# Cross-attention with six context places, probability and z transposes inside the scores, and a last product by halves

## What was changed

It makes these edits. The ring of raw context places has six places instead of four, and `xa` has one buffer instead of two, with the loads of x, xT and context interleaved anew. TensorE transposes the probabilities of tile t-1 after the first score chunk instead of after the sixth, and z of tile t-2 after the sixth chunk instead of after the scores; ScalarE and VectorE take the copies of both in the new order, and the square root moves from the end of a step into the next one. In the fold, the transposes of `wvT` come after the scores of the first tile, and the mean of tile 1 is transposed ahead of the eighth chunk of tile 0. The last down product makes the first half (g = 0) of its first four outputs, then their second half.

```diff
-    RING = 4
+    RING = 6
@@ SyncE
-            fold.load_wo(sp)
-            load_x(0)
-            fold.load_wv(sp)
-            first.load(sp, chunks=range(first.RING))
-            load_x(1)
-            sp.wait_ge(fold.wvT_done, 1)
-            load_mask(0)
-            first.load(sp, chunks=range(first.RING, DC))
+            fold.load_wo(sp)
+            load_xa(Tile(0, 0))
+            load_xT(Tile(0, 0))
+            fold.load_wv(sp)
+            first.load(sp, chunks=range(DC // 2))
+            load_xa(Tile(0, 1))
+            load_xT(Tile(0, 1))
+            first.load(sp, chunks=range(DC // 2, DC))
+            sp.wait_ge(fold.woaT_done, 1)
+            sp.wait_ge(fold.wvT_done, 2)
+            load_mask(0)
@@ SyncE, batch(b)
+                load_cx(b, range(CXR))
                     load_xa(Tile(b, 2))
-                load_cx(b)
+                    load_xT(Tile(b, 2))
+                load_cx(b, range(CXR, MC))
                 load_xb(Tile(b, 0))
                     load_mask(b + 1)
                     load_xa(Tile(b, 3))
-                    first.load(sp, b + 1, passed["sp"])
+                    load_xT(Tile(b, 3))
+                    first.load(sp, b + 1, range(first.RING))
                 load_xb(Tile(b, 1))
+                    first.load(sp, b + 1, range(first.RING, DC))
@@ TensorE, step
-                        if t1 is not None and c == (DC // 2 if tm1 is None else 0):
-                            if tm1 is None:
-                                pe.wait_ge(fold.wv_evac, 16)
+                        if t1 is not None and c == (DC - 1 if tm1 is None else 0):
                             mean_transposed(t1)
...
-                        if c == DC - 3 and tm1 is not None:
+                        if c == 0 and tm1 is not None:
                             prob_transposed()
+                        if c == DC - 3 and tm2 is not None:
+                            z_transposed()
+                    if tm1 is None:
+                        fold.turn_wvT(pe)
...
-                if tm2 is not None:
-                    wait(pe, z_ready, tm2.count())
-                    wait(pe, pT_lo, tm2.count() + 1 if tm1 is not None else NT)
-                    (eight transposes of z)
                 if tm1 is not None:
                     wait(pe, pT_lo, tm1.count())
+                    wait(pe, fold.wv_evac, 16)
...
                 if tm2 is not None:
+                    if t is None:
+                        z_transposed()
                     wait(pe, wvx_lo, 2)
@@ ScalarE, step
-                if odd:
-                    cx_high(t.batch, (3, 4))
                 (pT copy)
+                if t1 is not None or tm2 is not None:
+                    root(at.step, tm2, t1)
+                if odd:
+                    cx_high(t.batch, (3, 4))
+                (zT copy, moved up from behind x_high)
                 if t1 is not None:
                     x_high(t1)
...
-                        first.split_high(act, t.batch + 1, range(LATE))
-                if tm1 is not None or at(2) is not None:
-                    root(at.step, tm1, at(2))
+                        first.split_high(act, t.batch + 1)
                 (v copies)
-                if odd and t1 is not None:
-                    first.split_high(act, t.batch + 1, range(LATE, DC))
@@ ScalarE, before the steps
             fold.scale_a(act)
-            root(Tile(-1, 0), None, Tile(0, 0))
             fold.copy_woa(act)
+            root(Tile(-1, 1), None, Tile(0, 0))
@@ VectorE, step
+                if t1 is not None:
+                    x_center(t1)
+                (pT low part, moved up from behind cx_low(3, 4))
                 root_inverse(at.step)
                 (z, res_scale, res_bias)
-                    x_center(t1)
+                    x_scaling(t1)
                     cx_low(t.batch, (3, 4))
+                (zT low part, moved up from behind the score reduce)
...
+                if t is not None and tm1 is None:
+                    for n in range(4):
+                        fold.scale_wv(dve, n)
...
-                    first.split_low(dve, t.batch + 1, range(DC // 2, LATE))
+                    first.split_low(dve, t.batch + 1, range(DC // 2, DC))
                 (v low part)
-                    first.split_low(dve, t.batch + 1, range(LATE, DC))
@@ TensorE, feed-forward
+            def last_down(n, k):
+                pe.wait_ge(wd_lo, n * 2 + 2)
+                pe.wait_ge(hid_lo, n * 4 + 1)
+                for at in range(4):
+                    pe.wait_ge(added, n * ADDS + (at - 3))
+                    down_part(n, k, at, 0)
+                pe.wait_ge(hid_lo, n * 4 + 3)
+                for at in range(4):
+                    down_part(n, k, at, 1).then_inc(down_done, 1)
+                down(n, k, range(4, ADDS))
...
-            down(2 * NP - 1, 1)
+            last_down(2 * NP - 1, 1)
```

More of the change, by code:

```diff
@@ L104, in __init__ @@
             self.ps_wvT = [pb(f"ps_wvT{i}", [P, 512]) for i in range(4)]
[L105 to L106 removed]
+            self.ps_wv = [self.ps_woa[:], self.ps_wvT[0][:], self.ps_wvT[3][:], self.ps_wvT[2][:]]
         self.ident_zero, self.ident_ready = sem("ident_zero"), sem("ident_ready")
@@ L154, in make_woaT, with turn_woaT @@
         last.then_inc(self.woaT_done, 1)
-    def make_wvT(self, pe):
-        nc, LC, GP = self.nc, self.LC, self.GP
+    def turn_woaT(self, pe):
+        nc = self.nc
         pe.wait_ge(self.woaT_ready, 1)
@@ L162, in make_wvT @@
         last.then_inc(self.woa_done, 1)
+    def make_wvT(self, pe, half):
+        nc, LC, GP = self.nc, self.LC, self.GP
         pe.wait_ge(self.woa_ready, 2)
-        for hp in range(HP):
+        for hp in range(half * GP, (half + 1) * GP):
             if hp % LC == 0:
@@ L171, in make_wvT, with turn_wvT @@
                                         self.wv[:, hp, h * 512:(h + 1) * 512], start=True, stop=True)
[L172 to L175, removed]
+        last.then_inc(self.wvT_done, 1)
+    def turn_wvT(self, pe):
+        nc = self.nc
+        pe.wait_ge(self.wvT_ready, HP // self.GP * 2)
+        for g in range(HP // self.GP):
             for q in range(2):
@@ L199, in copy_woa, with copy_wvT @@
                                  self.ps_woa[rows, 0:DC * R].rearrange("p (c r) -> p c r", r=R), ACT.Copy).then_inc(self.woa_ready, 1)
[L201 to L205, removed]
+    def copy_wvT(self, act, g):
+        act.wait_ge(self.wvT_done, g + 1)
+        for h in range(2):
+            self.nc.scalar.activation(self.wvT[:, g, h * 512:(h + 1) * 512], self.ps_wvT[2 * g + h][:], ACT.Copy).then_inc(self.wvT_ready, 1)
     def find_valid(self, dve):
@@ L230, in __init__, with load @@
         self.hi, self.lo, self.used = sem("ctT_hi"), sem("ctT_lo"), sem("ctT_used")
-    def load(self, sp, b=0, passed=None, chunks=range(DC)):
+    def load(self, sp, b=0, chunks=range(DC)):
         for c in chunks:
-            wait_alone(sp, self.lo, b * DC + (c - self.RING + 1), passed)
-            sp.dma_start(self.raw[:, c % self.RING, :],
-                         self.dram["ctxT"][bass.ds(b, 1), c].rearrange("o p m -> p (o m)")).then_inc(self.loaded[c % self.RING], 16)
+            slot = (b * DC + c) % self.RING
+            wait(sp, self.lo, b * DC + c - self.RING + 1)
+            sp.dma_start(self.raw[:, slot, :],
+                         self.dram["ctxT"][bass.ds(b, 1), c].rearrange("o p m -> p (o m)")).then_inc(self.loaded[slot], 16)
     def split_high(self, act, b=0, chunks=range(DC)):
         for c in chunks:
-            wait(act, self.loaded[c % self.RING], (b * (DC // self.RING) + (c // self.RING + 1)) * 16)
+            slot = (b * DC + c) % self.RING
+            wait(act, self.loaded[slot], ((b * DC + c) // self.RING + 1) * 16)
             wait(act, self.used, b * (2 * DC) + (c + 1 - DC))
-            self.nc.scalar.activation(self.parts[:, c, 0, 0:M], self.raw[:, c % self.RING, :], ACT.Copy).then_inc(self.hi, 1)
+            self.nc.scalar.activation(self.parts[:, c, 0, 0:M], self.raw[:, slot, :], ACT.Copy).then_inc(self.hi, 1)
     def split_low(self, dve, b=0, chunks=range(DC)):
@@ L246, in split_low @@
             wait(dve, self.hi, b * DC + (c + 1))
-            self.nc.vector.tensor_sub(self.parts[:, c, 1, 0:M], self.raw[:, c % self.RING, :],
+            self.nc.vector.tensor_sub(self.parts[:, c, 1, 0:M], self.raw[:, (b * DC + c) % self.RING, :],
                                       self.parts[:, c, 0, 0:M].bitcast(F32)).then_inc(self.lo, 1)
@@ L324, in _, with load_cx @@
         def _(sp):
-            def load_cx(b):
-                for m in range(MC):
-                    wait_alone(sp, cx_lo, b * MC + (m - CXR + 1), passed["sp"])
+            def load_cx(b, ms):
+                for m in ms:
+                    wait(sp, cx_lo, b * MC + (m - CXR + 1))
                     sp.dma_start(ctx_raw[rows_of(m), m % CXR, :],
@@ L332, in load_xa, with load_xT @@
             def load_xa(t):
```

(134 more changed lines are left out.)

4 lines of the change are left out of this document (removed).

## What the kernel has to compute

```python
x = x + cross(layernorm(x), ctx, mask)
    # scores = h @ ctx.T / 32, masked, softmax over M, @ ctx, zero for an empty mask
h = layernorm(x)
a = attention(rmsnorm(h, ln1_w), Wq, Wk, Wv, Wo)      # causal, 16 heads
mod = 0.1 * tanh(a @ A)
g = rmsnorm(h, ln2_w)
gate = silu(g @ W_in.T + mod * (g @ A) @ B)
out = x + h + (gate * (g @ W_up.T)) @ W_down.T
```

## Baseline

| what | value |
|---|---|
| median of three runs | 2678.23 us |
| profiled execution, its own time | 2681.41 us |
| profiled execution, its span | 2679.5 us |
| TensorE busy (PE) | 2597.4 us, 97% |
| VectorE busy (DVE) | 1803.9 us, 67% |
| ScalarE busy (ACT) | 1047.4 us, 39% |
| mean granted clock of TensorE | 0.987 |

### Its profile

How to read it: one execution, slowest core, us unless ns; L and a number is a source line. 1 busy time by engine, 2 the same in 40 slices (tenths; PEclk the granted TensorE clock), 3 DMA queues, 4 the chain that set the end, 5 groups by cost and what they waited for, 6 DMA issues and landing times.

```text
span 2679.5 us, 39863 instructions
## 1 busy us (share of the span) xinstructions
PE 2597.4 (97%) x13352; PEld 2303.2 (86%) x13352; DVE 1803.9 (67%) x3481; ACT 1047.4 (39%) x2037; POOL 659.6 (25%) x478
## 2 busy tenths in 40 slices
PE   6999997999999899999999999998999999999999
PEld 3888886999999788888888888887888888888887
DVE  4888874777777576566656665677665666566656
ACT  3566653666666433222322232223332223222321
POOL 0011112000010142323232323223323232323231
PEclk8999998999999899999999999999999999999999
DMA  7888879100010221111121112154111111211122
GB/s 258 262 276 277 274 238 297 36 24 24 24 46 1 84 73 57 64 64 56 48 71 52 65 51 71 48 180 155 56 55 65 64 56 48 71 51 64 52 71 79
DMA packets 93094, 261.81 MB, mean 98 GB/s; under 512 B 9590, under 2 KB 34134, under 8 KB 92990
## 3 DMA queue, kind: packets, MB, share of 16 engines
q1 hardware_dynamic: 87358, 234.78, 26.5%
q0 software_dynamic: 5632, 25.69, 2.7%
HBM read 226.32 MB, written 34.12 MB: 97 GB/s over the span
## 4 chain that ended last, share of the span: by engine, by line
PE 63%; DMA 1%; DVE 1%; issue 0%; ACT 0%; POOL 0%; SPq 0%; DVEq 0%; ACTq 0%
PE ps_d L1325 23%; PE ps_w L1303 10%; PE ps_x L1303 10%; PE ps_y L1303 10%; PE ps_z L1303 10%; DMA wd_raw<-in_w_down 1%; DMA out<-out_acc 0%; PE ps_w L1311 0%; PE ps_y L1311 0%; PE ps_z L1281 0%; DVE wd L1482 0%; PE ps_y L1281 0%; DVE w L1478 0%; PE ps_x L1281 0%; DVE ffn_tmp L1490 0%
## 5 line engine op out<-in xcount | busy, mean ns | idle before, releaser
L1325 PE MATMUL ps_d<-wd,hid 128*128 128x512 f32 x2688 | 618.0, 390 | 2.6 <-issue 2.6
L1325 PEld LDWEIGHTS ps_d<-wd,hid 128*128 128x128 f32 x2688 | 505.6, 188 | 108.1 <-issue 3.0
L1243 POOL TENSOR_TENSOR w_raw<-w_raw,ln 128x1024 f32<-128x1024 f32 x128 | 241.5, 1907 | 847.8 <-DMA w_raw<-in_w_up 509.0
L1521 DVE TENSOR_TENSOR out_acc<-ps_d,out_acc 128x512 f32<-128x512 f32 x448 | 308.5, 689 | 165.6 <-PE ps_d L1325 161.7
L1384 ACT ACTIVATE wd<-wd_raw 128x1024 fp32r<-128x1024 f32 x64 | 67.9, 1061 | 587.2 <-PE ps_d L1325 467.0
L1478 DVE TENSOR_TENSOR w<-w_raw,w 128x512 fp32r<-128x512 f32 x257 | 198.6, 773 | 27.8 <-ACT w L1379 27.8
L1379 ACT ACTIVATE w<-w_raw 128x512 fp32r<-128x512 f32 x257 | 156.9, 622 | 98.2 <-POOL w_raw L1243 86.8
L1397 ACT ACTIVATE gate<-gate 128x448 f32<-128x448 f32 x128 | 74.0, 578 | 269.6 <-DVE gate L1490 269.6
L745 POOL TENSOR_TENSOR w_raw<-w_raw,s_tmp 128x512 f32<-128x512 f32 x65 | 86.2, 1326 | 312.8 <-DVE w L1478 312.2
L454 PE MATMUL ps_s<-z_first 128*112 128x376 f32 x768 | 148.3, 348 | 8.4 <-DVE z_first L247 8.4
L454 PEld LDWEIGHTS ps_s<-z_first 128*112 128x112 f32 x768 | 134.8, 183 | 12.7 <-DVE z_first L247 10.3
(11 more groups left out here) (239 smaller groups left out, 5035.5 us busy)
## 6 DMA issues: line engine op xcount, KB each, us to landing
w_raw<-in_w_in SPq DMA_DIRECT2D x66, 512.0 KB, 4.3
w_raw<-in_w_up SPq DMA_DIRECT2D x64, 512.0 KB, 4.2
wd_raw<-in_w_down SPq DMA_DIRECT2D x64, 512.0 KB, 5.0
ctT_raw<-in_ctxT SPq DMA_DIRECT2D x64, 375.0 KB, 8.8
ctx_raw<-in_ctx SPq DMA_DIRECT2D x40, 512.0 KB, 9.1
zT_dram<-z_last POOLq DMA_DIRECT2D x16, 896.0 KB, 5.3
z_first<-zT_dram SPq DMA_DIRECT2D x16, 896.0 KB, 11.7
xa<-in_x SPq DMA_DIRECT2D x16, 448.0 KB, 9.1
```

Of the source, the lines that this page charges most:

```text
L1243: nc.gpsimd.tensor_tensor(raw[:, i], raw[:, i], keep["ln2"][:].unsqueeze(2).to_broadcast([P, DC, P]), ALU.mult).then_inc(weights.scaled, 1)
L1325: last = nc.tensor.matmul(ps_d[(2 * k + at) % 4][:], hid[:, g, u, j * P:(j + 1) * P], wd[:, g, v, h * 512:(h + 1) * 512], start=(g == 0 an ...
L1521: nc.vector.tensor_tensor(part, ps_d[(2 * k + at) % 4][:], part, ALU.add).then_inc(added, 1)
```

## Expected

The prediction took TensorE to bound the kernel, idle in cross-attention only at waits on its own program order. Its terms, 6 + 8 + 4 - 5 - 2 + 2.5 = 13.5 us less, gave 2664.7; it predicted 2664.5 us, range 2653 to 2674.

## Timing with the edit

The kernel needs nearly the same time, 0.17% more.

The changed kernel took 2684.69 us (median of 12 runs, 2679.48 to 2691.01), against 2680.26 us for the kernel before in the same runs: ratio 1.0017, 95% interval 1.0009 to 1.0024. It is slower by 0.17%, or about 4 us, where the forecast had a gain of about 14 us.

A forecast was written before the change was run, and what follows sets the result against it.

The forecast's parts named there:

- strongest case for the other side: Even tiles: z late and the single x buffer holding loads, 3 us in each of eight batches, 2689 us; slower 0.06.
- The start: First tiles: the 5.6 us wait at tile 1's mean goes, the next mean's 4.8 us shrinks; 6 us gained.
- The low part of the probabilities: Steady steps, before the z transposes: earlier transposes of the probabilities remove about 8 of 11.1 us of TensorE waits.
- Context places: Steady steps: chunks 4 and 5 of the next batch no longer wait for a free place; about 4 of 8.4 us go.
- New waits for z: Even tiles: VectorE splits four chunks and centres x before z; seven new waits of 0.7 us, 5 us lost in all.
- The last steps: Last cross-attention steps: z's copies stand bare in front of the folded product; 2 us lost.
- The last down product: Kernel end: first halves fill the 2.63 us gap before the last down product; 2.5 us gained.

## Afterwards

### Why the prediction was wrong

The main cause of the outcome is that TensorE now asks for z of tile t-2 behind the sixth score chunk, while ScalarE and VectorE make it about 3 us later on every even tile, behind the split of context chunks 6 and 7. TensorE waited 23.5 us for z in eight steps. With those two chunks split behind z and nothing else altered, the waits fell to 2.6 us and the kernel took 2657.4 us, against 2684.7 us for the change and about 2680 us before it. With z transposed behind the scores again instead, it took 2666.9 us.

The step of the forecast that failed is its charge for these waits, seven of 0.7 us or 5 us in all. The seven measured 21.5 us, and the slower clock behind four of them cost 6.7 us more. Beside it, the 8 us credited to the early transposes of the probabilities did not come from them. The forecast's own strongest case for the other side, with z late on every even tile by 3 us and 2689 us in all, had this mechanism and nearly this size; slower had a chance of only 0.06. Its second half, that the single x buffer holds the loads, did not show: the waits for context did not grow in the steady steps.

- **The start, 6 us forecast.** Right in size: the first product of probabilities and context begins at 67.13 us instead of 73.89, 6.8 us less, and at 65.0 to 67.1 us in all kernels built on the change. The 5.6 us wait at the first mean went, and the first scores began 3.7 us sooner. But the wait at the next mean, which was to shrink from 4.8 us, grew to 7.2 us, because VectorE first spends 4.2 us on evacuating the fold's transposes, and the waits for context in the first tile grew from 2.0 to 4.7 us. That the sum came out is in part luck.
- **The low part of the probabilities, 8 of 11.1 us forecast.** This step failed too. It read the wait "for the low part of the probabilities" as a wait for their late transposes. With the early transposes put alone into the kernel before, the time did not move (ratio 1.0000, 0.9990 to 1.0010) and those waits rose to 14.7 us. The wait named VectorE's last operation in a full queue; the queue, not the transpose, was late. In the changed kernel those waits went because VectorE makes this part ahead of z, and TensorE waits for z instead.
- **Context places, 4 of 8.4 us forecast.** Right where it was meant: from the second batch on the waits for context fell from 6.4 to 2.1 us (they were 3.6 us in the kernel before with nothing altered but its last product, so the gain is 1.5 to 4.3 us). Over the whole stage they are 6.8 us, 1.6 us less, because of the growth in the first tile. ScalarE still waits in its program for chunk 6 (5.2 to 5.75 us in each even step from tile 4 on), where it waited 3.7 to 4.9 us for chunk 4 in the kernel before.
- **New waits for z, 5 us charged.** The mechanism was named, the size was not. The forecast charged 0.7 us a tile by counting the splits and the centring of x. It left out that the square root had moved behind the two splits that wait for a load, with a table load of 1.28 us in front of it, and that the low part of the probabilities stands ahead of z too. The waits on even tiles were 2.9 to 3.3 us each. That z would come late could be read ahead: in the kernel before, z was done 8.3 to 9.6 us after the first score of an even tile from tile 4 on, and the sixth chunk is done 7.0 us after it in the changed kernel, with z at 9.9 to 10.2 us. With the centring of x put behind z alone, the waits fell only to 20.8 us and the time to 2677.9 us; the low part of the probabilities ahead of z (0.85 us) was not tried by itself.
- **The clock, not in the sum.** In one even step the granted clock was 1.00 in dense work up to 176.6 us, then came 3.2 us without work, then 0.63 over the next 4.4 us, a mix of the levels of 1.2 and 2.4 GHz; 12 score matmuls took 3.82 us instead of about 2.3. The same eight transposes and 12 matmuls behind the seven waits on even tiles took 2.9 us three times (clock 1.00, behind waits of 2.98, 2.97 and 3.30 us) and 4.1 to 5.3 us four times (clock 0.50 to 0.67, behind waits of 2.93 to 3.23 us), 6.7 us in all over seven times 2.88. So the length of the wait does not tell the two apart. From 120 to 375 us, 528 score matmuls took 102.8 us against 97.6 us before, beside idle time that rose by 9.1 us. The page "TensorE: Matmul & The Clock Gate" of the Trainium skill (Part 1) gives the same two levels, half rate and full rate, as the only ones of an idle and a busy array; the two times of the same 12 matmuls, 3.82 and 2.3 us, agree with a stretch mostly at half rate.
- **The last steps, 2 us charged.** They came out even or better: from the last but one product of probabilities and context to the first product of self-attention it was 49.1 us against 50.3 us.
- **The last down product, 2.5 us forecast.** Right in mechanism, too small: the gap of 2.63 us went, and the product ran 1.5 us faster as well, because without the gap the clock did not fall (0.57 over the first 3.2 us behind the gap, 1.00 over the same product after). From the begin of the product just ahead of it to the end it was 25.6 us instead of 29.9, and alone in the kernel before this edit gave a ratio of 0.9981 (0.9970 to 0.9991).

Sum of what was measured: -6.8 at the start, +12.7 in the steps between, -1.2 in the last ones, -4.3 at the end and +2.8 in self-attention and the feed-forward stage between, which is 3.2 us more. Of the +2.8 us, 2.4 us had come when the first down product began, 475.6 us behind the first product of self-attention instead of 473.1. The stretch was longer by 0.6 and 0.7 us in the two kernels that add one edit to the kernel before, and by 1.5 to 4.2 us in those built on the change, also where the waits for z are gone; so it goes with the change, and its cause stays open.

### What to carry to other kernels

Before an operation of TensorE is moved forward, look up when its input is made, from the first instruction of the step, and what stands ahead of it in the program of every engine that makes it. Here z was ready at 8.3 us at the earliest in the kernel before, its new place came at 7.0 us, and the change itself moved z to about 10 us. A wait that names an engine's last operation can mean that this engine's queue is late, not that the operation's own input was; moving that input alone shows which. Work that can wait for a load, such as the split of chunks 6 and 7 where the ring has two places fewer than the batch has chunks, belongs behind what TensorE wants next, not ahead of it.

### What the runs showed of the hardware

A wait of 3.2 us in the midst of dense work was followed by a stretch with a granted clock of 0.63, and a wait of 2.63 us at the end of the kernel by one of 0.57, while behind a wait of 0.81 us in the kernel before the granted clock stayed at 1.00. Between these the outcome varied: behind waits of 2.97 to 3.30 us the clock stayed at 1.00 three times, and behind waits of 1.3 to 1.75 us it stayed there with z transposed behind the scores, but was 0.56 behind one of 1.75 us in the kernel before with only the probabilities moved. So the idle time of TensorE was not always the whole price: one wait of 3.2 us cost a further 1.5 us, the wait of 2.63 us a further 1.5 us, and three waits of about 3 us nothing further. The table load with which ScalarE switches between exponential and square root took 1.28 us each time, in the middle of the chain to z; the page "ScalarE: Activation LUTs" of the Trainium skill (What ACT_TABLE_LOAD costs) states about 1283 ns for the load, and the trace agrees. The page adds a drain of about 1380 ns to each switch, which the trace does not show: in one step the load begins 0.01 us behind the copy ahead of it, and the square root 0.02 us behind the load.
